# Row maxima turned in four 32x32 blocks and moved in two transfers, the tail of the down projection reordered, and all rows of u issued by SyncE

### What does this kernel compute?

```python
xn = layernorm(x)                            # x: (4, 256, 512), float32
# attention: 32 query heads of 16, one shared key and value head, causal
q = (xn @ wq).reshape(B, T, 32, 16); k = xn @ wk; v = xn @ wv
scores = einsum('bqhd,bkd->bhqk', q, k) / sqrt(16)
s = softmax(where(causal, scores, -inf)) @ v @ wo      # heads joined before wo
# feed-forward, hidden size 1376, each product with a LoRA of rank 16
lin(a, w, A, B) = a @ w.T + 2 * ((a @ A.T) @ B.T)
f = lin(silu(lin(xn, w1, A1, B1)) * lin(xn, w3, A3, B3), w2, A2, B2)
out = x + s * silu(f)
```

### What was edited?

The transpose of the maxima becomes four of 32x32 each, which lay the blocks side by side in 32 partitions, and two transfers in place of eight move them to `stack`. PV of unit 10 comes after group 8 of slot 12 instead of group 9; two merges, (3, 0) and (5, 0), move from (3, 10) to (4, 2) and from (10, 1) to (10, 2). The last eight groups of each half of the down projection take another order. All six transfers of u per half are issued by SyncE.

```diff
-M_DMAS = 8
+M_DMAS = 2
...
-PV_IN = {16: 3}
+PV_IN = {12: 8, 16: 3}
...
-UP_MERGE_IN = {(1, 0): (0, 8), (1, 1): (0, 10), (2, 0): (2, 1), (2, 1): (2, 7), (3, 0): (3, 10), (3, 1): (6, 1),
-               (4, 0): (7, 7), (4, 1): (8, 8), (5, 0): (10, 1), (5, 1): (10, 12)}
+UP_MERGE_IN = {(1, 0): (0, 8), (1, 1): (0, 10), (2, 0): (2, 1), (2, 1): (2, 7), (3, 0): (4, 2), (3, 1): (6, 1),
+               (4, 0): (7, 7), (4, 1): (8, 8), (5, 0): (10, 2), (5, 1): (10, 12)}
...
-                if half == 0 and k == HT - 1 and n >= 2:
-                    group += [("gate", 0, 2 * pair), ("gate", 0, 2 * pair + 1)]
                 groups.append(group)
 
         last = groups[-8:]
-        groups[-8:] = [last[n] for n in (0, 1, 2, 4, 3, 6, 5, 7)]
+        groups[-8:] = [last[n] for n in (0, 1, 2, 4, 7, 6, 3, 5)]
+        if half == 0:
+            groups[-3] += [("gate", 0, 0), ("gate", 0, 1)]
+            groups[-1] += [("gate", 0, 2), ("gate", 0, 3)]
         return groups
...
-    steps += [("umove", 0, 0), ("umove", 0, 1), ("xt", 4), ("xt", 5), ("xt", 6), ("xt", 7)] + [("xlo", i) for i in range(4, 8)] + [("lora", 1), ("w", "la", 0)]
+    steps += [("xt", 4), ("xt", 5), ("xt", 6), ("xt", 7)] + [("xlo", i) for i in range(4, 8)] + [("lora", 1), ("w", "la", 0)]
...
-    steps += [("vt", 0), ("kv", 1), ("kcopy", 1), ("klo", 1), ("ulo", 1), ("spread", 1), ("qmove", 1), ("umove", 1, 0), ("vcopy", 1),
-              ("umove", 1, 1)]
+    steps += [("vt", 0), ("kv", 1), ("kcopy", 1), ("klo", 1), ("ulo", 1), ("spread", 1), ("qmove", 1), ("vcopy", 1)]
...
-        mturn = sb("mturn", [P, TURN])
+        mturn = sb("mturn", [TURN, P])
...
-        def m_rows(u, e, n):
+        def m_rows(u, e):
 
             r0 = e * UPPER + QK_ROWS
-            rows = stack[(u // 2) % 2][r0:r0 + 2].bitcast(F32).rearrange("r j (t b q) -> r (j t) b q", t=2, b=2)
-            return rows[:, :, u % 2, n * TURN:(n + 1) * TURN]
+            return stack[(u // 2) % 2][r0:r0 + 2].bitcast(F32).rearrange("r j (t b q) -> r (j t) b q", t=2, b=2)[:, :, u % 2, :]
...
-                    sp.dma_start(u_rows(half, 0, blk), u_source(0, part)).then_inc(u_moved[half], 16)
+                    for w in range(2):
+                        sp.dma_start(u_rows(half, w, blk), u_source(w, part)).then_inc(u_moved[half], 16)
...
-                for n in range(P // TURN):
-                    for e in range(2):
-                        r0 = n * TURN + e * TURN // 2
-                        sp.dma_start(m_rows(u, e, n), mturn[r0:r0 + TURN // 2, :]).then_inc(m_moved, 16)
+                for e in range(2):
+                    sp.dma_start(m_rows(u, e), mturn[e * TURN // 2:(e + 1) * TURN // 2, :]).then_inc(m_moved, 16)
...
-                elif kind == "umove":
-
-                    _, half, part = step
-                    act.wait_ge(u_lo if part else u_hi, half + 1)
-                    for blk in ((2,) if part else (0, 1)):
-                        nc.scalar.dma_start(u_rows(half, 1, blk), u_source(1, part)).then_inc(u_moved[half], 16)
...
-                        nc.vector.transpose(mturn[:], msplit[:].bitcast(F32)).then_inc(m_ready, 1)
+                        for n in range(P // TURN):
+                            block_rows = slice(n * TURN, (n + 1) * TURN)
+                            last = nc.vector.transpose(mturn[:, block_rows], msplit[block_rows, :].bitcast(F32))
+                        last.then_inc(m_ready, 1)
```

### What does the profiler show before the change?

The page is one execution under the profiler, slowest core; times in us unless marked ns, Lnnn a source line. Parts: engine busy times, 40 slices in busy tenths (PEclk is TensorE's granted clock), DMA queues, the critical chain, the costliest instruction groups (busy, mean ns, idle before and its releaser), DMA issues.

```text
span 312.3 us, 7023 instructions
## 1 busy us (share of the span) xinstructions
PE 304.8 (98%) x2553; PEld 236.2 (76%) x2553; DVE 225.1 (72%) x796; ACT 124.5 (40%) x190; POOL 137.3 (44%) x134
## 2 busy tenths in 40 slices
PE   7999999999999989999999999998999999999996
PEld 3976888778688777778778777867678768687885
DVE  7885987956796978399897849898676672553544
ACT  4766426024415431623515152545517355732000
POOL 1636294204306362563414133837779213793000
PEclk9999999999999999999999999999999999999999
DMA  7996473206301922082163118127321000220122
GB/s 233 325 275 117 129 118 105 67 3 101 66 3 32 150 62 65 22 170 71 37 103 70 25 52 132 39 69 114 92 71 51 22 4 0 69 67 2 67 103 101
DMA packets 17354, 26.57 MB, mean 85 GB/s; under 512 B 4484, under 2 KB 5092, under 8 KB 17320
## 3 DMA queue, kind: packets, MB, share of 16 engines
q1 hardware_dynamic: 17128, 25.92, 35.6%
q10 hardware_dynamic: 192, 0.20, 0.3%
HBM read 16.86 MB, written 2.10 MB: 61 GB/s over the span
## 4 chain that ended last, share of the span: by engine, by line
PE 84%; DVE 7%; SPq 3%; DMA 3%; issue 1%; ACT 1%; POOL 0%
PE bank L802 31%; PE bank L902 19%; PE bank_pair L673 4%; PE bank_pair L674 4%; PE bank_pair L675 4%; PE bank_pair L870 4%; PE bank_pair L831 2%; DVE bank_pair L1226 2%; PE bank_pair L857 2%; PE bank_pair L706 2%; PE bank_pair L874 2%; PE bank_pair L838 2%; DMA stack<-qsplit 2%; SPq L618 2%; PE bank_pair L854 2%
## 5 line engine op out<-in xcount | busy, mean ns | idle before, releaser
L802 PE MATMUL bank<-xsplit,w 64*128 64x512 f32 x1056 | 138.8, 392 | 0.0
L802 PEld LDWEIGHTS bank<-xsplit,w 64*128 64x128 f32 x1056 | 100.7, 185 | 14.6 <-issue 1.4
L1226 DVE CUSTOM_DVE_ANT_0 bank_pair<-bank_pair,mask 128x256 f32<-128x256 f32 (+1 forms) x256 | 82.8, 395 | 19.0 <-PE bank_pair L831 18.0
L1056 ACT ACTIVATE p<-bank_pair 128x1024 f32<-128x1024 f32 x48 | 48.5, 1028 | 55.8 <-PE bank_pair L854 49.9
L1381 POOL TENSOR_SCALAR_AFFINE_SELECT p<-p 128x512 f32<-128x512 f32 (+1 forms) x48 | 37.7, 789 | 67.0 <-ACT p L1056 66.8
L1317 POOL TENSOR_TENSOR w<-raw,w 128x512 fp32r<-128x512 f32 x22 | 28.3, 1295 | 45.4 <-DVE mturn L1242 27.4
L902 PE MATMUL bank<-w,xsplit 64*128 64x512 f32 x336 | 41.8, 390 | 0.3 <-PE bank L902 0.3
L902 PEld LDWEIGHTS bank<-w,xsplit 64*128 64x128 f32 x336 | 31.9, 185 | 7.1 <-issue 1.5
L1226 DVE DVE_READ_ACCUMULATOR2_ANT rowmax<- 128x1 f32 x256 | 36.9, 144 | 0.0
L1045 ACT ACTIVATE g<-bank 128x512 f32<-128x512 f32 x22 | 13.2, 599 | 42.2 <-PE bank L802 34.6
L902 PE MATMUL bank<-w,wq_s 64*128 64x512 f32 x192 | 24.7, 392 | 0.8 <-DVE g L1210 0.8
(11 more groups left out here) (125 smaller groups left out, 419.4 us busy)
## 6 DMA issues: line engine op xcount, KB each, us to landing
stack<-qsplit SPq DMA_DIRECT2D x48, 128.0 KB, 4.4
raw<-in_w13T SPq DMA_DIRECT2D x22, 256.0 KB, 4.6
raw<-in_w2T SPq DMA_DIRECT2D x11, 256.0 KB, 2.9
g<-in_x SPq DMA_DIRECT2D x8, 256.0 KB, 5.2
stack<-mturn SPq DMA_DIRECT2D x128, 2.0 KB
raw<-in_xT SPq DMA_DIRECT2D x8, 256.0 KB, 2.9
outT<-p SPq DMA_DIRECT2D x7, 256.0 KB, 2.0
raw<-in_wq SPq DMA_DIRECT2D x4, 256.0 KB, 5.1
```

The lines of the kernel that those rows point to most:

```text
L802: mm = pe.matmul(bank[2 * half + w][:, :], w13[rows, t % 2, w, w_part, c * P:(c + 1) * P], x_parts(c, half)[m_part][rows], start=not strai ...
L1056: nc.scalar.activation(out, aux_both(step)[:, :, :], ACT.Exp, scale=SCORE_SCALE).then_inc(exp_done, 1)
L1226: last = nc.vector.tensor_tensor_reduce(out=scores, in0=scores, in1=m, scale=1.0, scalar=-3.0e38, op0=ALU.add, op1=ALU.max, accum_out=out)
```

### How long did it take before?

| | |
|---|---|
| time, median of 3 runs | 313.54 us (313.23 to 314.09) |
| profiled execution, its own time | 314.0 us |
| its span in the profile | 312.3 us |
| TensorE busy | 304.8 us (98%) |
| VectorE busy | 225.1 us (72%), 796 instructions |
| ScalarE, GpSimd busy | 124.5 us (40%), 137.3 us (44%) |
| granted TensorE clock | 9 (90% of full speed or more) in all 40 slices |

### What happened to the run time?

The kernel now needs 1.1% more time.

The changed kernel took 317.53 us (median of 6 runs, 316.88 to 318.22), the kernel before, run beside it and earlier, 314.35 us (6 runs, 313.23 to 315.0). The ratio is 1.0109, with a 95% interval of 1.0083 to 1.0134: slower, by about 3.4 us by the ratio and 3.2 us between the medians. The forecast was 312.8 us, within 311.4 to 314.2.

The account below looks back on a forecast made before the run. The prediction took TensorE as the bound, busy 304.8 of 312.3 us. Its terms, -1.1 - 0.2 - 0.3 + 0.5 + 0.3 + 0.1, summed to -0.7 us, so 312.8 us, range 311.4 to 314.2.

Parts of the forecast that it names:

- TensorE is the bound, and only its waits count: Whole kernel: TensorE is busy 304.8 of 312.3 us, so only its own few waits can be shortened.
- 0.6 us more of VectorE per unit, about 10 us in all: Turning the maxima: four 32x32 transposes add an estimated 0.6 us of VectorE per unit, 10 us in all.
- Most of it is hidden: VectorE's longer work: mostly hidden, with +0.5 us at the last gate before the down projection and +0.3 us at merges.
- this way to the other side: Merges and gates delayed 0.2 us in most of sixteen slots: 3 us, 314.9 us; slower by over 0.3% had chance 0.17.
- The wait for query rows goes, -1.1 us: Query rows issued behind the maxima: SyncE is 3.7 us sooner with two transfers, so the wait goes, -1.1 us.
- The new order of the last eight groups, -0.2 us: Last eight groups: neighbours using the same banks with crossed row groups are parted, most drains go, -0.2 us.
- The merge moved to (4, 2), -0.3 us: Merge moved from (3, 10) to (4, 2): it no longer stands between two exponentials, -0.3 us.
- Rows of u on SyncE, +0.1 us: At the start: SyncE issues six rows of u in about 4 us instead of three in 2.09, 0 to +0.3 us.
- PV one group earlier in slot 12 does not help: PV before the last gate: no help, since its result's transpose already starts when VectorE comes free; no gain counted.

Follow-up runs that it names:

- the two experiments on the kernel before: Kernel before with only the maxima's four 32x32 transposes and two transfers: 317.8 us; kernel before with three spare 32x32 transposes per unit, eight transfers: 318.17 us.

### Why was the prediction wrong?

The main cause of the measured outcome is VectorE's time for the four transposes of 32x32. Each takes 200 ns, hardly less than the 211 ns of the single one of 128x32, and they run one behind the other: VectorE's next instruction starts 0.87 us after the first of them, against 0.14 us before, 0.73 us more in 12 of the 16 units and 0.01 to 0.64 us more in the other four. With the maxima turned and moved as before in the changed kernel, and all else kept, the time fell from 1.0109 to 0.998 times that of the kernel before (313.78 us). The kernel before with nothing added but three small transposes per unit took 318.17 us, ratio 1.0121. The changed kernel with one block turned instead of four, but its two transfers kept, took 313.68 us, ratio 0.9959. So the cost goes with the three added transposes, and not with the transfers or the other parts.

Step by step:

- **TensorE is the bound, and only its waits count.** Right, but it was read the wrong way. The prediction took the list of waits of the kernel before as nearly all there was, and so looked for the places where a wait could shrink. TensorE, busy 98% of the time, had many places in which it needed a result that VectorE gave just in time: apart from the start of the kernel, nine waits for VectorE, 4.1 us in all, stand in the changed kernel where there were two, 1.1 us in all.
- **0.6 us more of VectorE per unit, about 10 us in all.** Right in size: VectorE's busy time rose from 225.1 to 234.1 us. The Trainium skill, in "VectorE: DVE Perf Modes", section on the TRN2 errata, says that a fixed cost is paid per instruction and that many small tiles pay it each; its formula for a float32 tensor_tensor, (N + 151) / 0.96, which it compares with measurements at N = 512 and 2048, gives an estimate of 191 ns for N = 32. By that rule, the trace agrees: 199 to 204 ns each, 0.84 us for four.
- **"Most of it is hidden": of VectorE's longer work only +0.5 us at the last gate and +0.3 us at merges reaches TensorE.** This is the step that failed. It cost 4.4 us, not 0.8. The start of every group of feed-forward products, compared between the two traces, slips in the stretches with the maxima by 1.07 us up to the start of slot 3, 0.58 us in slots 4 and 5 and 2.72 us from slot 6 to 14; with the maxima turned as before the same stretches slip by 0.2, 0.0 and 0.04 us. The single steps are 0.25 us in slot 0 (0.18 of it also with the maxima turned as before), 0.8 us in slot 1, 0.6 in slot 5, 0.7 in slot 7, 0.4 in slot 8 and 0.8 in slots 11 and 12: all of the extra 0.73 us in the worst, nothing that comes from the maxima in slots 2, 3, 9 and 10. At the steps the trace names what TensorE waited for: gates, merges or the turned PV that stand behind the maxima on VectorE, as in slot 1, where the group waited 0.82 us for the gate. The prediction named this way to the other side (0.2 us in most slots, 3 us, 314.9 us), but as the unlikely case, and too small per slot. At the last gate before the down projection, where the forecast put most of the cost, TensorE waited 0.6 us instead of 0.8: TensorE was held up earlier in the same slot, by about 0.45 us.
- **The wait for query rows goes, -1.1 us.** Right in kind: with two transfers instead of eight SyncE comes to the query rows sooner, and at that place the changed kernel makes good 1.32 us. But about 0.5 us of it comes without that: the changed kernel with the maxima turned and moved as before made good 0.53 us there and still waited 0.55 us, and the kernel before with three small transposes per unit added, also with eight transfers, made good 0.51 us. That leaves about 0.8 us to the two transfers.
- **The new order of the last eight groups, -0.2 us.** Right in kind, too small: each of the two tails gave back 0.32 us at once, and both with what is around them 0.8 to 0.9 us, in all three traces with the new order (the changed kernel, the same with the maxima turned as before, the same with one block turned) and in neither of the two experiments on the kernel before. The table of waits of the kernel before showed only 0.15 us per switch of row groups; the start of the next group showed 0.32.
- **The merge moved to (4, 2), -0.3 us.** Wrong. The wait of 0.34 us between the exponentials went, but the forecast didn't ask what the merge would hold up in its new place. It gained 0.83 us where it had been and lost 1.01 us where it went (0.25 us of each is the merge's own product, which only moves), since VectorE then is in the middle of the maxima and TensorE's next score product waits 0.5 us for a bank that they hold. The net of +0.18 us is the same in all three traces with this move: ahead of both places they are 1.94, 0.92 and 1.80 us behind the kernel before, and behind both places 2.12, 1.09 and 1.98 us.
- **Rows of u on SyncE, +0.1 us.** Too small, and for another reason than forecast. The second half's product with u, which the forecast looked at, did not wait in the changed kernel (it waited 0.35 us in the trace with one block turned). But six issues instead of three for the first half put off the query rows of the first unit, from 21.01 to 23.91 us, and the first score product waited 0.40 us for them (0.63 us with the maxima turned as before). The group behind it slips by 0.57 to 0.87 us in the three traces with this part, and by nothing in the two experiments on the kernel before. In those two TensorE waited elsewhere, 0.41 and 1.26 us, for the first half's rows of u; it did so neither in the kernel before nor in the three traces with this part, so whether the part takes such a wait away is not shown. Timeline of the kernel before:

```profile
21.01 3.95 SPq L609 DMA_DIRECT2D stack<-qsplit  x6
```

Timeline of the changed kernel; the six issues of 3.72 us are those of the second half, which the forecast had at about 4 us:

```profile
23.91 3.83 SPq L609 DMA_DIRECT2D stack<-qsplit  x6
...
31.72 3.72 SPq L594 DMA_DIRECT2D ust<-g  x6
32.46 0.51 PE L829 MATMUL bank_pair<-kst,stack 48*128 48x256 f32 x4 [0.40 <-DMA stack<-qsplit]
```

- **PV one group earlier in slot 12 does not help.** Right: with the maxima turned as before, the group that PV now precedes starts 1.5 us later and the next one is made good by 1.49 us.

The sum with the measured sizes, from the starts of the groups in the changed kernel: +0.24 ahead of all this, +0.63 for the query rows at the start, +4.37 for VectorE, +0.18 for the merge, -1.32 for the wait, -0.86 from the tails to the end: 3.24 us, beside 3.4 us by the ratio and 3.2 us by the medians.

### What carries over to other kernels?

Count the instructions a change adds to a busy helper engine at their own measured price, however few elements they have (here 200 ns for a quarter of the partitions, 211 ns for all), and look in the trace at what the bounding engine needs from it next: do that slot by slot, since the waits that exist today do not show how near the others are. A saving on an issuing queue is worth only the waits that end on it (here one, at most 1.3 us), while a cost on a chain that is near critical can be paid in many rounds (here 0.4 to 0.8 us in each of six slots). Before trusting a net of several terms, ask which term occurs 16 times and which once.

### What did the runs show that had not been expected?

- The single transpose of 128x32 is nearly free to its successor: it takes 211 ns, but where nothing else holds it the next instruction starts 140 ns after it does. Four small ones of 200 ns start 210 ns apart, and take 0.84 us together, so the exchange costs up to 0.73 us and not 0.63.
- A group of products that swaps the row groups of a pair of banks right behind its neighbour is written down with 0.15 us of idle time, but removing the swap moved the next group forward by 0.32 us. The list of waits understates such a switch.
- The start of a kernel varies between executions by about a microsecond: at the first group of slot 0 the traces of the five other kernels stand between -0.15 and +1.27 us from the kernel before, and the one furthest behind (the kernel before with three small transposes per unit added) has the start of the kernel before, unchanged; it waited 1.26 us there for the rows of u, for which TensorE's product did not wait in the kernel before. Here a single trace says nothing about terms of half a microsecond that lie ahead of it; differences between two places of the same trace do.
